# Which engine adds the residual: VectorE for every output tile, or GpSimd for most of them

**Profile.** How to read it: one execution, slowest core, us unless ns; L and a number is a source line. 1 busy time by engine, 2 the same in 40 slices (tenths; PEclk the granted TensorE clock), 3 DMA queues, 4 the chain that set the end, 5 groups by cost and what they waited for, 6 DMA issues and landing times.

```text
span 1039.0 us, 22042 instructions; the slowest of 8 cores (1032.3 to 1039.0 us)
## 1 busy us (share of the span) xinstructions
PE 915.7 (88%) x8238; PEld 398.4 (38%) x8364; DVE 633.2 (61%) x888; ACT 464.2 (45%) x621; POOL 96.6 (9%) x173
## 2 busy tenths in 40 slices
PE   1767999999999999999999889888888889989885
PEld 1333444444444444434334334333333334434331
DVE  5534465678988999899999642225322532253468
ACT  1434233222222222222222467666666669667670
POOL 1000110000000000000000111012010211010000
PEclk9988999999999999999999899999999995899999
DMA  9951642002221222121212101011010105107535
GB/s 217 235 119 22 90 75 40 1 1 32 31 33 29 33 30 38 24 39 24 41 22 41 21 2 32 2 32 24 10 32 1 32 1 93 22 2 202 175 103 173
DMA packets 36375, 56.59 MB, mean 54 GB/s; under 512 B 3248, under 2 KB 19632, under 8 KB 36272
## 3 DMA queue, kind: packets, MB, share of 16 engines
q0 software_dynamic: 15120, 27.62, 18.2%
q1 hardware_dynamic: 21152, 27.55, 8.7%
HBM read 74.39 MB, written 8.39 MB: 80 GB/s over the span
## 4 chain that ended last, share of the span: by engine, by line
PE 75%; DVE 9%; issue 7%; ACT 6%; POOL 1%; DMA 1%; DVEq 0%; ACTq 0%; SPq 0%; POOLq 0%
PE PS L561 74%; ACT pT L1082 4%; DVE Lc L920 2%; POOL pT L554 1%; DVE Dc L932 1%; DVE hbuf L965 1%; DMA hbuf<-x 1%; PE PS L621 1%; DVE Yc L917 1%; DVE hbuf L820 1%; DVE Lc L915 1%; DVE hbuf L821 1%; ACT L1109 0%; DVE mp L900 0%; ACT hbuf L1043 0%
## 5 line engine op out<-in xcount | busy, mean ns | idle before, releaser
L561 PE MATMUL PS<-xnT,ring 128*128 128x512 bf16 x1492 | 358.1, 386 | 22.8 <-ACT pT L1109 17.9
L900 DVE TENSOR_REDUCE mp<-PS 128x2 f32<-128x1024 f32 (+3 forms) x320 | 325.9, 1061 | 46.2 <-PE PS L561 43.7
L1082 ACT ACTIVATE pT<-PS 128x1024 bf16<-128x1024 f32 (+1 forms) x288 | 264.2, 971 | 86.8 <-PE PS L561 86.1
L561 PEld LDWEIGHTS PS<-xnT,ring 128*128 128x128 bf16 x1536 | 141.6, 99 | 195.5 <-issue 54.2
L561 PE MATMUL PS<-hbuf,ring 128*128 128x512 bf16 x710 | 180.5, 393 | 30.9 <-DVE Dc L932 22.4
L1109 ACT ACTIVATE pT<-PS 128x512 bf16<-128x512 f32 x96 | 57.3, 597 | 150.2 <-PE PS L561 150.1
L1112 ACT ACTIVATE pT<-PS 128x512 bf16<-128x512 f32 x96 | 57.3, 597 | 138.5 <-PE PS L561 135.2
L561 PEld LDWEIGHTS PS<-hbuf,ring 128*128 128x128 bf16 x768 | 67.7, 100 | 112.9 <-issue 52.9
L561 PE MATMUL PS<-qT,kT 32*128 32x256 bf16 (+2 forms) x1270 | 89.8, 292 | 15.5 <-DVE hbuf L965 8.4
L915 DVE COPY Lc<-PS 128x256 f32<-128x256 f32 x32 | 13.6, 423 | 116.7 <-PE PS L561 116.6
L932 DVE COPY Dc<-PS 128x512 f32<-128x512 f32 x32 | 22.0, 688 | 101.6 <-PE PS L561 101.4
(11 more groups left out here) (73 smaller groups left out, 587.5 us busy)
## 6 DMA issues: line engine op xcount, KB each, us to landing
hbuf<-xT SPq DMA_DIRECT2D x32, 256.0 KB, 5.8
out<-hbuf SPq DMA_DIRECT2D x32, 256.0 KB, 2.4
ring<-wg POOLq DMA_DIRECT2D x24, 256.0 KB, 4.3
ring<-wu POOLq DMA_DIRECT2D x24, 256.0 KB, 4.7
hbuf<-wqkv POOLq DMA_DIRECT2D x24, 256.0 KB, 4.3
ring<-wd POOLq DMA_DIRECT2D x24, 256.0 KB, 4.9
hbuf<-x SPq DMA_DIRECT2D x8, 512.0 KB, 11.6
vS<-x SPq DMA_DIRECT2D x8, 512.0 KB, 19.0
```

The costliest lines, as they stand in the source:

```text
L561: return pe.matmul(out, lhsT, rhs, start=start, stop=stop, skip_group_check=True)
L900: ve.tensor_reduce(mp_buf(t, g)[:, 2 * hp:2 * hp + 2, c], pr[:, :, 0:N], AX.X, ALU.max).then_inc(m_v, 1)
L1082: sc.activation(pT[n % 2][:, hp * 1024:(hp + 1) * 1024].rearrange("p (h q) -> p h q", h=2)[:, :, 0:N], PS[:, b * 512:(b + 2) * 512].rearrange(
```

**Starting point.**

| | before |
|---|---|
| time, median of 3 runs | 1040.65 us (1040.43 to 1041.92) |
| time of the profiled execution | 1040.55 us |
| its span on the slowest core (core 2) | 1039.0 us |
| TensorE matmul busy | 915.7 us, 88% |
| VectorE busy | 633.2 us, 61% |
| ScalarE busy | 464.2 us, 45% |
| GpSimd busy | 96.6 us, 9% |
| chain of waits that ended last | TensorE 75%, VectorE 9%, ScalarE 6%, GpSimd 1% |

**Computes.**

```python
xn = _layernorm(x, axis=-1)
s = _L0_attn_ref(xn, ...)          # 16 heads, 32 latent channels each, causal; ends with
                                   #   y @ cproj_w.T + cproj_b
g = _silu(_L0_ffn_ref(xn, ...))    # gate, up and down product with int weights
x = x + s * g                      # the residual, added last
return x
```

**Modification.** Of the 32 additions, 26 are done by GpSimd: all 16 of the first two chunks, and of the other 16 those whose number is not 1 modulo 3. VectorE keeps tiles 16, 19, 22, 25, 28 and 31. The additions have two semaphores, one for each engine, and whoever waits for the addition of tile `n` (the store, and the product that reuses the temporary) counts on the one that belongs to it. On GpSimd the addition of a tile comes where the tile's last matmul stands in the plan; on VectorE it comes, as before, after the next tile's product.

```diff
+ON_V = [n >= 16 and n % 3 == 1 for n in range(32)]
...
+        add_p = sem("add_p")
...
+        def added(eng, n):
+
+            eng.wait_ge(add_v if ON_V[n] else add_p, ON_V[:n + 1].count(ON_V[n]))
...
             for n in range(32):
                 ch, d = n // 8, n % 8
-                sy.wait_ge(add_v, n + 1)
+                added(sy, n)
...
+            def residual(n):
+                ch, d = n // 8, n % 8
+                k = ITEM_NO[("CP", d, ch)]
+                po.wait_ge(xt_in[ch], 16 * NCT)
+                po.wait_ge(done[FB[k]], FU[k] + 1)
+                po.tensor_tensor(xt_piece(d, ch), tmp_f(n), xt_piece(d, ch), ALU.add
+                                 ).then_inc(add_p, 1)
+
...
+                    if ITEMS[k][0] == "CP":
+                        n = 8 * ITEMS[k][2] + ITEMS[k][1]
+                        if not ON_V[n]:
+                            residual(n)
                 if e[0] == "X":
...
                 if n >= 4:
-                    ve.wait_ge(add_v, n - 3)
+                    added(ve, n - 4)
...
-                if n >= 1:
+                if n >= 1 and ON_V[n - 1]:
                     residual(n - 1)
...
-            residual(31)
+            if ON_V[31]:
+                residual(31)
```

**Estimate beforehand.** VectorE was taken to bound the last 15 output tiles, with GpSimd narrowly setting the pace after the change. 4.8 us gained, 1.2 off for masks, 0.2 back: 3.8, rounded up to 4.1, giving 1036.5 us, range 1033.5 to 1039.3.

**Outcome.** New time over old: 1.0037, so close to no change.

The changed kernel is slower: 1044.29 us (median) against 1040.43 us, 3.9 us more, a ratio of 1.0037 with a 95% interval of 1.0022 to 1.0052.

What follows compares the result with a forecast made beforehand.

Steps and rivals of the forecast that it cites:

- the way it named to a slower kernel: Last stretch: GpSimd additions take 2.1 us under contention, ten 21 us; with held masks 1043 us; chance of slower 0.05.
- VectorE bounds the last stretch: Tiles 17 to 31: VectorE starts a tile every 1.26 us; sharing additions ends them at 1031.4, 4.8 us earlier.
- GpSimd's additions do set the pace: Last stretch: ten GpSimd additions take 14 us, 2.8 us for three tiles, against TensorE's 2.7 and VectorE's 2.6.
- The estimate of twice the one-input mask: GpSimd addition: twice the mask's 0.67 us, so 1.3 us, or 1.4 us where VectorE reads the same memory.
- the sum: Last stretch: ten GpSimd additions, 14 us from the first product's end at about 1017.4, end at 1031.4.
- The last 0.3 us of the forecast gain: Gain of 3.8 us rounded up to 4.1 us for a GpSimd addition that may be cheaper.
- Held-up masks: Diagonal attention steps: an addition just before holds up GpSimd's mask, 0.7 us at the last, 1.2 us in all.
- VectorE's being free sooner: Set against the held-up masks: 0.2 us given back since VectorE is sooner free.
- The 17 tiles among the attention steps gain nothing: The 17 earlier tiles: TensorE paces the attention steps, so taking their additions from VectorE brings almost nothing.

**Why the prediction was wrong.**

The forecast was 4.1 us less (1036.5 us); the kernel took 3.9 us more (1044.29 against 1040.43 us).

- **The main cause: GpSimd's closing DRAIN.** The step that failed: the prediction let the kernel end as long after the last addition as before, 2.8 us, and so put at nothing whatever else lies behind that addition than the stores. Measured were 8.3 us. GpSimd's program is closed by a DRAIN, an instruction of its sequencer that ends 8.6 us after its last work, and before the change that ran unseen, since GpSimd had nothing to do in the last 26 us. With its last addition at 1033.9 us the DRAIN ends at 1042.6, 4.9 us after the last store. When the kernel before was given nothing but a wait of GpSimd for the last addition, it went from 1040.32 to 1045.73 us. When the additions of tiles 25 to 31 were all VectorE's again, the changed kernel went from 1044.29 to 1040.47 us, although its last addition then ended 1.7 us later. Nothing in the forecast had this term, and the way it named to a slower kernel was another, contention that would make GpSimd's additions 2.1 us long (measured: 1.44). The trace of before has the DRAIN's row, 9.3 us from 1011.8 us, and the forecast did not use it.
- **VectorE bounds the last stretch, and sharing its additions shortens it: right.** The forecast let VectorE share the additions of the last 15 tiles with GpSimd and had 4.8 us less; measured were 3.75 (19.58 to 15.83 us). GpSimd's additions do set the pace, at 14.39 us for ten where 14 were estimated from the mask; 2.9 us for three tiles against 2.8, narrowly over TensorE's 2.75. The estimate of twice the one-input mask held well: 1.26 us alone against 1.3, 1.44 us with VectorE adding too against 1.4. The 0.4 us over the 14 are part of the 1.05 us by which the gain fell short; the rest is that the sum stopped at GpSimd's last addition, while VectorE's for tile 31 ends 0.55 us later, and that the first of the ten starts 0.1 us later behind its product than assumed. The last 0.3 us of the forecast gain were added for a GpSimd addition that might be cheaper than 1.4 us; it was not.
- **Held-up masks: right in mechanism, half the size.** At three attention steps GpSimd comes to its causal mask only after an addition, and TensorE waits for the mask. The forecast took 1.2 us off for this, less 0.2 us for VectorE's being free sooner, 1.0 in all. TensorE's three waits for the mask grew by 0.64, 0.70 and 0.69 us, 2.0 in all, and nothing was given back. With the first 16 additions on VectorE again the waits were as before and the time fell by 2.0 us. The forecast had about 0.7 us for the last mask, which held, and "perhaps less" for the earlier two, without a row; but TensorE had already waited 0.27 and 0.21 us for these before, so nothing was left to hide the delay.
- **The 17 tiles among the attention steps gain nothing: right**, and so giving GpSimd 16 of their additions was pure cost: whoever does them, most steps from one product to the next are 2.2 us long, and TensorE sets that.
- **No third cost of size.** With both costs taken out, and GpSimd adding six tiles only, the kernel took 1038.06 us, 2.3 us less than before (1040.32 us; ratio 0.9977, 0.9967 to 0.9987), where 1038.2 was expected from the two costs alone. The two engines do slow each other, by 0.3 us on each addition that VectorE starts meanwhile, but that is inside the 15.83 us.

In sum: -3.75 us in the last stretch, +1.99 us of masks, +5.55 us after the last addition (2.79 to 8.34), +3.8 us in the span. Of the 5.55 us the wait for the DRAIN is 4.9 - 0.2 = 4.7; the other 0.8 or so is that the last store landed 3.4 us after the last addition instead of 2.6, which cost nothing by itself, since the DRAIN ended later still. Why the stores were slower is not shown. By the first number alone the change would have gained.

**What to carry to other kernels.**

Before giving an engine work near the end of a kernel, look at what closes its program. Here GpSimd has to be done 8.6 us before the last store lands to cost nothing, so the last tiles belong to VectorE and GpSimd can help only in the middle. And before giving work to an engine that idles but sometimes serves the bottleneck in order (the mask), see whether the bottleneck already waits for it: if it does, work put ahead costs nearly its full delay (here the mask started 0.8 us later, and TensorE waited 0.6 to 0.7 us longer, three times).

**What was not expected of the hardware.**

- The DRAIN at the end of GpSimd's program takes 8.64 us even when GpSimd has done nothing for 24 us. Those of ScalarE (recorded with 1.44 us), VectorE (1.04 to 1.41) and TensorE (1.05) end within about 0.1 us of the engine's last work, so that nearly all of their recorded length is that work; SyncE's is 0.007 us. For GpSimd it was 8.6 to 8.7 us from the end of its last work to the DRAIN's end in the kernel before and in the changed one alike. What it does in that time no run here shows.
- The Trainium skill, "VectorE: DVE Perf Modes", section "The DRAIN you can't avoid", describes boilerplate DRAINs of about 12 ns on all five engines. SyncE's 7 ns at the end of its program is of that size. GpSimd's 8636 ns after idling is not, and there the measurement decides; whether the page means these instructions, no run here shows.
- An addition of VectorE grows from 0.68 to 1.0 us (up to 1.40 in one profile) when it starts while GpSimd adds, and one of GpSimd from 1.26 to 1.44 us on average, at most 1.71; VectorE's product with one input in PSUM stays at 0.74 to 0.75 us.
